# A scan layer and a routed expert layer on one core: intermediates in PSUM, later tail stages, clearing by row, 2 KB runs

### Which function is being tuned?

```python
x                                   # (8, 512, 128); each of 8 rows has its own six modulation vectors
h = layernorm(x) * (1 + ca) + sa
x = x + ga * mamba_block(h)         # rms, in_proj, causal conv of 4 taps, silu, x_proj, softplus(dt),
                                    # scan over 512 steps: 256 channels x 16 states, out_proj,
                                    # + residual, rms, gated feed-forward of 512, + residual
h = layernorm(x) * (1 + cb) + sb
x = x + gb * moe(h)                 # 160 experts, top 8 of sigmoid(router) + shared expert, 128 -> 64 -> 128
```

### Which lines change?

Four things are done together. (1) Intermediates of both layer norms, of the residual additions and of the shared expert's gate are written in place into the PSUM banks F, T0 and T1 and no longer into SBUF tiles. (2) Stages get later slots; the tail has up to 38, and those from 32 on run in the next body, as `late`. The scatters begin at half-step pair 3. (3) Row m's new quads of expert slots are cleared just ahead of its scatters, with a semaphore for each parity. (4) Slot s of a quad is at DRAM row 4p+i and no longer 128i+p, so that a partition's four rows are one run of 2 KB; the scatter indices are rearranged for that. The loads x1s_in and g2_in move from GpSimd's queue to SyncE's.

```diff
@@ interleaved
+    behind = Stream(iter(()))
     for m in range(rows):
+        late = behind
         behind = Stream(tail(m - 1) if m else iter(()))
...
-            behind.to(2 * n)
-            before.to(2 * n)
-            scan(m, n)
-            behind.to(2 * n + 1)
-            before.to(2 * n + 1)
-        behind.to(END - 1)
+            for slot in (2 * n, 2 * n + 1):
+                if slot % 2:
+                    scan(m, n)
+                late.to(SLOTS + slot)
+                behind.to(slot)
+                before.to(slot)
+        late.to(END - 1)
         before.to(END - 1)
...
+    behind.to(END - 1)
     Stream(tail(rows - 1)).to(END - 1)
@@ layout of a quad
-            return ap[q * QUAD * P:(q + 1) * QUAD * P, :].rearrange("(i p) d -> p i d", p=P)
+            return ap[q * QUAD * P:(q + 1) * QUAD * P, :].rearrange("(p i) d -> p i d", p=P)
@@ SyncE: clearing
-                    for k in range(2 * g, min(2 * g + 2, N_CLEAR)):
-                        clear(k)
+                    for q in CLEAR[0][2 * g:2 * g + 2]:
+                        clear(0, q)
+                    if m and m - 1 < rows - 1 and NS - 4 <= n:
+                        for q in CLEAR[m][(n - NS + 4) * 2:(n - NS + 5) * 2]:
+                            clear(m, q)
@@ GpSimd: scatters, loads of a row's end
-                if m >= 2:
-                    scatter(m - 2, 2 * n)
-                    scatter(m - 2, 2 * n + 1)
+                if m >= 2 and n >= FIRST:
+                    for k in range((n - FIRST) * TILES * TOPK // (NS - FIRST), (n - FIRST + 1) * TILES * TOPK // (NS - FIRST)):
+                        scatter(m - 2, k)
...
-                if r >= 2:
-                    pool.wait_ge(o_done.sem, r - 1)
-                pool.dma_start(x1s_in[r % 2][:, :, :], tiles_of(x1s_dram, r)).then_inc(x1s_back[r % 2].sem, 16)
-                pool.dma_start(g2_in[r % 2][:, :], mod_of(r, G2, 1)).then_inc(g2_back[r % 2].sem, 16)
@@ VectorE: norm of the front
-                yield 1
+                yield 0
...
+                if m:
+                    dve.wait_ge(bT_done.sem, bT_done.by(m - 1))
-                centred(m, x_tm[m % 3], mv, mod_f[m % 2][:, SC1, :], hs_tm, hs_done)
+                centred(m, x_tm[m % 3], mv, mod_f[m % 2][:, SC1, :], F_tm, hs_done)
...
-                shifted(m, hs_tm, rstd1, mod_f[m % 2][:, SH1, :], h_tm[m % 3], h_done)
+                shifted(m, F_tm, rstd1, mod_f[m % 2][:, SH1, :], h_tm[m % 3], h_done)
@@ VectorE: residual and norm of the tail
-                nc.vector.tensor_tensor(att_tm[:, :, :], T0[:, :].rearrange("p (t d) -> p t d", t=TILES),
-                                        hid_tm[:, :, :], ALU.add).then_inc(att_done.sem, 1)
+                nc.vector.tensor_tensor(T0_tm, T0_tm, hid_tm[:, :, :], ALU.add).then_inc(att_done.sem, 1)
...
-                nc.vector.tensor_tensor(x1_tm[:, :, :], gat_tm[:, :, :], x_tm[m % 3][:, :, :], ALU.add)\
-                    .then_inc(x1_done.sem, 1)
+                nc.vector.tensor_tensor(x1_tm[:, :, :], T0_tm, x_tm[m % 3][:, :, :], ALU.add).then_inc(x1_done.sem, 1)
...
-                shifted(m, hs2_tm, rstd2, mod[:, SH2 - G1, :], h2_tm[m % 2], h2_done)
+                shifted(m, T0_tm, rstd2, mod[:, SH2 - G1, :], h2_tm[m % 2], h2_done)
@@ VectorE: indices
-                nc.vector.tensor_scalar(idx[:, m, :, :], keys_i[:, :, :], KEY - 1, None, ALU.bitwise_and)\
+                nc.vector.tensor_scalar(idx_p[:, :, :], keys_i[:, :, :], P - 1, 2, ALU.bitwise_and, ALU.logical_shift_left)\
                     .then_inc(sorting.sem, 1)
+                nc.vector.tensor_scalar(idx_i[:, :, :], keys_i[:, :, :], 7, QUAD - 1, ALU.logical_shift_right,
+                                        ALU.bitwise_and).then_inc(sorting.sem, 1)
+                nc.vector.tensor_scalar(idx_q[:, :, :], keys_i[:, :, :], KEY - QUAD * P, None, ALU.bitwise_and)\
+                    .then_inc(sorting.sem, 1)
...
+                nc.vector.tensor_tensor(idx_p[:, :, :], idx_p[:, :, :], idx_i[:, :, :], ALU.bitwise_or).then_inc(sorting.sem, 1)
...
+                nc.vector.tensor_tensor(idx[:, m, :, :], idx_p[:, :, :], idx_q[:, :, :], ALU.bitwise_or).then_inc(sorting.sem, 1)
@@ VectorE: shared expert and sum
-                nc.vector.tensor_tensor(s_g[:, :, :], mod[:, G2 - G1:G2 - G1 + 1, :].to_broadcast([P, TILES, DM]),
-                                        T1[:, :].rearrange("p (t d) -> p t d", t=TILES), ALU.mult).then_inc(s_sum.sem, 1)
-                yield 31
+                nc.vector.tensor_tensor(T1_tm, mod[:, G2 - G1:G2 - G1 + 1, :].to_broadcast([P, TILES, DM]), T1_tm, ALU.mult)\
+                    .then_inc(s_sum.sem, 1)
+                yield 37
...
-                nc.vector.tensor_tensor(x1s_tm[:, :, :], s_g[:, :, :], x1_tm[:, :, :], ALU.add).then_inc(x1s_done.sem, 1)
+                nc.vector.tensor_tensor(x1s_tm[:, :, :], T1_tm, x1_tm[:, :, :], ALU.add).then_inc(x1s_done.sem, 1)
```

More of the change, by code:

```diff
@@ L43 @@
 LAG = 3
+SLOTS = 2 * NS
+FIRST = 3
 END = 10 ** 6
@@ L230, in build @@
         e_sorted_f = sb("e_sorted_f", [P, TILES, TOPK])
+        idx_p = sb("idx_p", [P, TILES, TOPK], I32)
+        idx_i = sb("idx_i", [P, TILES, TOPK], I32)
+        idx_q = sb("idx_q", [P, TILES, TOPK], I32)
         idx = sb("idx", [P, rows, TILES, TOPK], I32)
@@ L238, in build @@
         w_all = sb("w_all", [P, rows, TILES, TOPK])
-        s_h = sb("s_h", [INTER, SEQ])
-        s_g = sb("s_g", [P, TILES, DM])
+        s_h = f_act[0:INTER, 0, :]
         x1s_tm = sb("x1s_tm", [P, TILES, DM])
@@ L276, in build @@
         y_v = y[:, :].rearrange("p (h s) -> p h s", h=HALVES)
+        F_tm, T0_tm, T1_tm = (t[:, :].rearrange("p (t d) -> p t d", t=TILES) for t in (F, T0, T1))
         x_bank = [b_bank, F]
@@ L282, in build @@
         ident_zero, ident_done, made = sig("ident_zero"), sig("ident_done"), sig("made")
-        zeroed, cleared = sig("zeroed"), sig("cleared")
+        zeroed, cleared = sig("zeroed"), [sig(f"cleared{i}") for i in range(2)]
         prep, prep_w = sig("prep"), sig("prep_w")
@@ L366, in build @@
         N_PREP, N_MADE = 13, 10
-        N_CLEAR = -(-pages // 8)
+        CLEAR = [range(quads_before(m - 1) if m else 0, quads_before(m)) for m in range(rows)]
+        CLEARED = [16 * sum(len(CLEAR[k]) for k in range(m % 2, m + 1, 2)) for m in range(rows)]
         FIRST_SUM = quads_before(0) + 8
@@ L404, in _, with clear @@
             sp.wait_ge(zeroed.sem, 1)
[L406 to L409, removed]
+            def clear(m, q):
+                if m >= 2 and q == CLEAR[m][0]:
+                    sp.wait_ge(cleared[m % 2].sem, CLEARED[m - 2])
+                sp.dma_start(quad_of(xs_dram, q), zero[:, :, :]).then_inc(cleared[m % 2].sem, 16)
             for m in range(rows):
@@ L440, in _, with load_row_end, end_at @@
             sp.wait_ge(map_out.sem, 1)
+            def load_row_end(r):
+                if r >= 2:
+                    sp.wait_ge(o_done.sem, r - 1)
+                sp.dma_start(x1s_in[r % 2][:, :, :], tiles_of(x1s_dram, r)).then_inc(x1s_back[r % 2].sem, 16)
+                sp.dma_start(g2_in[r % 2][:, :], mod_of(r, G2, 1)).then_inc(g2_back[r % 2].sem, 16)
+            def end_at(r):
+                return W_RING + 1 + (SUM_AT[TILES * (r - 2) + TILES - 1] if r >= 2 else 0)
             for q in range(quads):
                 load_weights(q)
+                for r in range(rows):
+                    if q == end_at(r):
+                        load_row_end(r)
+            for r in range(rows):
+                if end_at(r) >= quads:
+                    load_row_end(r)
             for i in range(2):
@@ L502, in scatter @@
                 if k == 0:
-                    if m == 0:
-                        pool.wait_ge(cleared.sem, 16 * N_CLEAR)
+                    if CLEAR[m]:
+                        pool.wait_ge(cleared[m % 2].sem, CLEARED[m])
                     pool.wait_ge(sorting.sem, sorting.by(m))
@@ L530, in front @@
                     .then_inc(r3_done.sem, 1)
-                yield 20
+                yield 23
                 pool.wait_ge(pc_done.sem, pc_done.by(m))
@@ L552, in tail @@
                         scatter(m - 1, k)
-                yield 7
+                yield 8
                 pool.wait_ge(ss2_done.sem, ss2_done.by(m))
@@ L561, in tail @@
                         scatter(m - 1, k)
-                yield 17
+                yield 19
                 pool.wait_ge(ln2_mv.sem, ln2_mv.by(m))
@@ L637, in front @@
                 for h in range(HALVES):
-                    yield 5 + 3 * h
+                    yield 7 + 3 * h
                     if h:
@@ L649, in front @@
                 for h in range(HALVES):
-                    yield 12 + 2 * h
+                    yield 14 + 2 * h
                     if h:
@@ L656, in front @@
                         .then_inc(z_mm.sem, 1)
-                yield 16
+                yield 18
                 pe.wait_ge(z2_done.sem, z2_done.by(m))
@@ L663, in front @@
```

(36 more changed lines are left out.)

104 lines of the change are left out of this document (49 added, 55 removed).

### What did one profiled run look like?

One profiled execution on the slowest core, in us unless ns is written; L12 is line 12 of the kernel. 1 busy time (PEld: TensorE's weight loads), 2 busy tenths in 40 slices (PEclk: granted clock), 3 DMA queues, 4 the chain that ended last, 5 costly groups with the idle time before them and its releaser, 6 DMA issues.

```text
span 1631.5 us, 14821 instructions
## 1 busy us (share of the span) xinstructions
PE 978.1 (60%) x4133; PEld 499.3 (31%) x4133; DVE 958.9 (59%) x1587; ACT 489.4 (30%) x963; POOL 892.7 (55%) x803
## 2 busy tenths in 40 slices
PE   3386976785885785785786874614766766620000
PEld 1132442342341342342342432303544544410000
DVE  2379689688788788788788885340111233342333
ACT  1334323323332332433423420102445444410000
POOL 1146342674675675675675866452000766677775
PEclk9588877887777887887887877656999878965555
DMA  2489611112112112111111211036999999952221
GB/s 80 136 246 294 186 49 39 52 58 64 57 51 66 60 52 65 60 54 64 58 57 55 84 50 34 33 92 174 311 308 339 338 328 325 335 146 64 64 64 49
DMA packets 277795, 205.60 MB, mean 126 GB/s; under 512 B 23369, under 2 KB 250698, under 8 KB 277714
## 3 DMA queue, kind: packets, MB, share of 16 engines
q1 hardware_dynamic: 141602, 109.04, 22.6%
q10 hardware_dynamic: 118832, 59.42, 12.4%
q0 software_dynamic: 17280, 36.21, 7.1%
HBM read 128.80 MB, written 75.78 MB: 125 GB/s over the span
## 4 chain that ended last, share of the span: by engine, by line
DVE 28%; PE 26%; DMA 14%; POOL 12%; issue 11%; ACT 8%; ACTq 1%; POOLq 0%; DVEq 0%
DMA xs<-slot_in 13%; POOL got L587 8%; DVE state L1029 7%; DVE dbx L1020 4%; PE y L622 4%; POOL slot_in L507 3%; DVE h_tm L1002 2%; PE t L712 2%; PE t L722 2%; PE t L723 2%; PE t L702 2%; PE t L690 2%; ACT da L823 1%; PE f_bank L596 1%; PE t L777 1%
## 5 line engine op out<-in xcount | busy, mean ns | idle before, releaser
L491 POOL TENSOR_TENSOR rd<-state,c_bc 128x1024 f32<-128x1024 f32 x128 | 301.8, 2359 | 191.3 <-issue 92.1
L587 POOL DMA_INDIRECT got<-slot_out,idx x256 | 246.5, 963 | 253.4 <-DMA slot_out<-e_out 153.1
L622 PE MATMUL y<-rd,ident 128*128 128x512 f32 x512 | 308.8, 735 | 3.9 <-POOL rd L491 3.9
L1029 DVE TENSOR_TENSOR_SCAN state<-da,dbx 128x1024 f32<-128x1024 f32 x128 | 291.9, 2281 | 16.3 <-ACT da L823 13.8
L507 POOL DMA_INDIRECT slot_in<-h_tm,idx x256 | 256.4, 1002 | 82.2 <-issue 63.2
L823 ACT ACTIVATE da<-dt,a_neg 128x511 f32<-128x511 f32 x256 | 175.9, 712 | 181.2 <-DVE state L1029 97.5
L986 DVE SCALAR_TENSOR_TENSOR e_h<-e_th,t 128x256 f32<-128x256 f32 x104 | 43.8, 421 | 275.5 <-ACT e_th L972 260.2
L1020 DVE TENSOR_TENSOR dbx<-dtx,b_bank 128x1024 f32<-128x1024 f32 x128 | 156.7, 1225 | 76.2 <-PE b_bank L604 72.5
L622 PEld LDWEIGHTS y<-rd,ident 128*128 128x128 f32 x512 | 104.9, 223 | 131.7 <-issue 120.6
L604 PE MATMUL b_bank<-b_cm,pick 48*128 48x512 bf16 x128 | 58.2, 455 | 101.1 <-DVE dbx L1020 92.0
L596 PE MATMUL b_bank<-ident,xs 128*128 128x128 f32 x208 | 38.2, 312 | 85.0 <-DMA xs<-slot_in 85.0
(11 more groups left out here) (222 smaller groups left out, 1603.1 us busy)
## 6 DMA issues: line engine op xcount, KB each, us to landing
ws<-in_expert_w SPq DMA_DIRECT2D x416, 96.0 KB
c_bc<-c_rows SPq DMA_DIRECT2D x128, 256.0 KB, 3.2
slot_in<-zero SPq DMA_DIRECT2D x52, 512.0 KB, 5.9
xs<-slot_in ACTq DMA_DIRECT2D x104, 256.0 KB, 5.6
slot_out<-e_out ACTq DMA_DIRECT2D x104, 256.0 KB, 4.4
slot_in<-h_tm,idx POOLq DMA_INDIRECT x256, 2.3
got<-slot_out,idx POOLq DMA_INDIRECT x256
x_tm<-in_x SPq DMA_DIRECT2D x8, 256.0 KB, 4.9
```

What stands on the lines that cost most here:

```text
L491: nc.gpsimd.tensor_tensor(rd[g % RD_RING][:, :, :], state[g % STATE_RING][:, :, :], c_bc[g % C_RING][:, :].rearrange("p (o s) -> p o s", o ...
L587: nc.gpsimd.indirect_dma_start(out=got[i % G_RING][:, j, :], out_offset=None, in_=ys_dram[0:quads_before(r) * QUAD * P, :], in_offset=bass ...
L622: done = nc.tensor.matmul(y_v[:, h, :], ident[:, :], rd[g % RD_RING][:, h, :], start=False, stop=g % NS == NS - 1)
L1029: nc.vector.tensor_tensor_scan(state[g % STATE_RING][:, :, :].rearrange("p h s -> p (h s)"), da[g % DA_RING][:, :, :].rearrange("p h s -> ...
```

### How fast was the old version?

| | |
|---|---|
| time, median of 3 runs | 1636.64 us (1632.15 to 1640.22) |
| the profiled execution's own time | 1633.29 us |
| span of its trace | 1631.5 us |
| granted TensorE clock, mean | 0.769 of full speed |
| TensorE busy | 978.1 us (60%) |
| VectorE busy | 958.9 us (59%) |
| GpSimd busy | 892.7 us (55%) |
| ScalarE busy | 489.4 us (30%) |
| chain that ended last | VectorE 28%, TensorE 26%, DMA 14%, GpSimd 12%, issue 11%, ScalarE 8% |

### What was predicted before the run?

VectorE was taken as busiest in the bodies (99.90 of 122.95 us), DMA as binding the expert stretch (share 1.04). Sum: 1636 - 63 - 5 - 20 - 5 + 6, about 1550 us, range 1490 to 1612.

### What happened to the run time?

The edit saved 3.6% of the run time.

The changed kernel takes 1575.89 us (median of 4 runs, 1571.55 to 1582.94), beside 1634.74 us for the kernel before on the same chips. The ratio is 0.964, with a 95% interval of 0.9595 to 0.9685. The time lies in the range that was given, 26 us above the predicted 1550.

The account below looks back on a forecast made before the run.

Parts of the forecast that it names:

- The expert stretch, 20 us from 2 KB runs: Expert stretch, bound by DMA: 2 KB runs instead of 512 B packets save about 11% of 56% of 327 us, 20 us.
- The last gathers, 5 us: Gathers at the end: still issued one after another, but loads taken off that queue may give 5 us.
- the last tail, 6 us the other way: After the last body: row 6's late stages now run there, ahead of the last tail, adding 6 us.
- The first body, 5 us from fewer clears: First scan body: perhaps 5 us saved because fewer slots are cleared there.
- The bodies, 63 us in seven: Seven scan bodies of about 123 us: each 9 us shorter, 63 us in all.
- operations that read PSUM instead of SBUF: VectorE in each body: x1s_tm saves 1.6 us, the eight shifts 2.0 + 1.6 us, about 5 us together.
- half of a 9.4 us wait from the later slots: VectorE's idle time before dbx in each body: spreading the last stages over 38 slots gives back half of 9.4 us.
- new index operations: Each body: new index arithmetic adds some five short operations, about 1 us.
- The way to a slower kernel: Shared PSUM banks make each body wait 3 us more and 2 KB runs give nothing: 1655 us; chance of slower 0.08.

### Why was the prediction right or wrong?

The main cause of the measured gain, 1634.74 to 1575.89 us, is shorter scan bodies: 44 of the 62 us between the two traces. With the PSUM operands and the later slots both taken back, a body takes 126.25 us. The PSUM operands alone take off 7.1 us, and the later slots alone 6.6; both together take off 6.6, no more than one of them. The 2 KB runs give another 17 to 20 us in the expert stretch.

**The expert stretch, 20 us from 2 KB runs: right, its size partly by luck.** The stretch fell from 317.2 to 297.1 us. With the 512 B runs put back alone it was 318.2 us, and the kernel took 1588.0 us; the seven traces with 2 KB have 297 to 308 us, 300.7 on average. The prediction took its rate, 20.7 B/ns an engine, from GpSimd's queue as one with packets of about 2 KB. The trace has no such packets there: 2,096 of 4 KB and 1,944 of 4 B average to that. The packets of xs and e_out reached 23.1 B/ns, from 18.5. That is 20% off 56% of the DMA time, 35 us of 317, of which the stretch shows 17 to 20. The rest shows in the DMA share, which fell from 1.04 to 0.99: the engines are no longer as full. So a rate put too low and a gain passed on too fully offset each other. The Trainium skill says in "Perfetto Trace Analysis", section "DMA Optimizations", that transfers under 2 KB carry a significant overhead each; the two rates agree.

**The last gathers, 5 us, and the last tail, 6 us the other way: right.** They are -5.1 and +7.5 us. The gathers' part was not tried by itself. With the leftover stages run in their own body the stretch after the last body was 127.3 us instead of 131.2, so they are 4 of the 7.5 us; with the old slots it was 122.2.

**The first body, 5 us from fewer clears: the number right, the cause wrong.** It fell by 4.8 us. With all slots cleared first, as before, it stayed at 76.6 us; with the old slots it was 80.5, with the SBUF tiles 78.4. The later slots did it, together with the PSUM operands, and the agreement is luck.

**The bodies, 63 us in seven: too much, and here a step failed.** The prediction put 9 us on each: 5 from operations that read PSUM instead of SBUF, half of a 9.4 us wait from the later slots, less 1 for new index operations. It got 3.3 on bodies 3 to 6, and 39 in the seven. Each part alone is worth at least what was said. The step that failed is adding them:

| bodies 3 to 6, mean | slots of before | later slots |
|---|---|---|
| SBUF intermediates | 126.25 us | 119.7 us |
| PSUM intermediates | 119.1 us | 119.65 us |

(All four have the 2 KB runs, the clearing by row and the later scatters.) The times say the same: 1624.46, 1582.57, 1582.9 and 1575.89 us. Either one alone is worth 42 us (40 and 44 by the ratios to the kernel before, beside which each ran) and the second adds 7 (5 to 10 by the ratios), which is hardly more than the runs scatter. In a body, 9.7 us were added up where both give 6.6. The other 2.3 us of the shortfall are in the rest of the change: without both parts a body is 3.3 us above the 123.0 of the kernel before, where 1 was put for the index operations. These did take 1 us more there; the rest is other operations that wait longer.

VectorE's long operations explain a third to a half of what either part takes off a body. GpSimd's product with C (rd, 2.35 us, 16 times a body) holds up some of the VectorE operations that read SBUF alone. With half of that product left out, top_inv, an operation on four elements a partition, fell from 2246 to 1171 ns, and it ended 0.03 us after an rd's end both times; the body fell from 119.65 to 112.6 us. At the old slots x1s_tm ran inside an rd in 0.69 us with one PSUM operand and took 2.31 us without. The Trainium skill states this rule in "SBUF — State Buffer", section "Who interferes with whom": VectorE with two SBUF inputs contends with a GpSimd instruction that reads SBUF, and with at most one it does not, outside the two-port modes. The trace agrees, down to the centring, which writes PSUM, reads two SBUF operands, and still had one of four operations at 2.47 us where the others took 0.35.

So of the operations seen, one is long if it has two SBUF operands, or is a tensor_scalar or a cast that reads SBUF, and meets an rd. Taking away one such operation, or moving it, changes which one comes next. In the changed kernel h_tm and x1s_tm gave up 5 us a body, and top_inv, keys_i, rounded, a centring and one of the slot sums took as much; VectorE's busy time in body 4 was 99.90 us before and 100.45 after. The prediction counted the waits that it removed and took the other operations' durations as fixed.

The rest is idle time. Against the body of 126.25 us, the PSUM operands alone took 3.7 us off VectorE's busy time and 3.4 off its idle time; the later slots alone took off 2.2 and 4.3. The later slots were expected to halve the idle time before dbx, and it went from 9.4 to 5.0 us. But a wait of 4.5 us for TensorE before hid_tm took its place. It was 4.7 us with no stages left over to the next body and 0.4 with the old slots, so it comes with the later slots; which stages of TensorE stand before it was not tried. Idle time fell by 4 us in a body all the same, since VectorE's waits for ScalarE before top (3.2 us) and before state (2.0) went away, and those the prediction did not name.

The index operations were put at 1 us a body. At the later slots, bodies 2 and 7 were 2 us shorter without them and bodies 3 to 6 0.3 us.

**The way to a slower kernel** was that shared banks would lengthen the chain by 3 us a body. In the changed kernel VectorE is idle 0.1 us before the centring that waits for bank F, and TensorE has no wait for x1s_tm in bodies 3 to 6, so the shared banks cost nothing there. (The run with SBUF tiles, 119.7 us, keeps these waits and can't show it.)

What stays open: body 1 fell from 125.5 to 108.7 us, of which 7 is the leftover work that goes into body 2 (115.7 with it kept); the rest goes as in the other bodies, with 126.4 us when both parts are taken back and 117.7 with the PSUM operands alone. What then holds a body at 119 to 120 us, whichever of the two is in place, was not isolated; with half of rd it was 112.6, so GpSimd's product is part of it. That run also took 17 us of work off GpSimd. TensorE's granted clock differed too, 0.75 to 0.77 in the bodies with both parts taken back and 0.78 to 0.85 with either one, and its share in the 7 us was not separated.

### What carries over to other kernels?

When two parts of a change may cure the same wait, price each alone, and take the larger and not the sum as the cautious forecast: here 42 us each, and 49 together. A wait behind another engine's long instruction belongs to whatever operation of the kind it holds up meets it next; so look for every operation that could, and ask which will be next when one is removed. An operation of four elements that takes as long as the other engine's instruction, and ends with it, is such a wait, and it is shown as busy time.

### What did the runs show of the hardware?

- Waiting behind GpSimd is counted as VectorE's busy time: top_inv (128x4) 170 ns in the kernel before, 2246 after, with rd at 2.34 us.
- A PSUM destination does not protect: the centring of two SBUF operands into PSUM took 0.35 us apart from rd, and 2.47 us for the one of four that began inside it. One PSUM source does: 692 ns for 128x512 inside an rd, 2312 without.
- Not every operation that reads SBUF alone is held up: MAX8 over 128x160 in SBUF took 0.3 us inside an rd of 2.35 us, and the CAST of 128x32 right behind it 1.00 us, until the rd's end, where it takes 0.18 elsewhere.
- On the queue of xs and e_out, packets of 2 KB (with some smaller) moved 23.1 B/ns an engine, packets of 512 B 18.5, in stretches where the DMA share was 0.99 to 1.04.
- Clearing 27 MB of DRAM slots up front, beside the first two bodies, cost no time: bodies 0 and 1 were 76.6 and 108.7 us, the same as with clearing by row.
